# A ten-round search of expert bounds, and moved comparisons, norm and modulation, in a sparse-attention and expert-choice block

## The diff under test

- The search has ten rounds of three bits. The 30 bits of a probability are split into two halves of 15, each held as a float; five rounds search the upper half, then a joined key is formed and five rounds search the lower half. In each round VectorE counts above four candidates and ScalarE sums the signs against three more; one matmul sums all seven over an expert's rows. The multiply for the step goes into the instruction that makes the next candidates.
- The modulation products that are formed by columns are one of six slices instead of four; the modulation by rows comes after the first group's own keys instead of before its first query rows, on TensorE and on ScalarE. The rank of the first group is read from PSUM earlier.
- Between the first two masks of a group VectorE now does the feature comparison of a tile, the statistics of a norm, or the scaling of the second norm; before, these stood behind the second mask. The second norm is spread over two groups (half in each), and that of the third batch is done in the second and third group of the last batch.
- Constants and the end of the modulation are formed in later groups; two loads of x are issued ahead of a store.

```diff
--- before.py
+++ after.py
...
         def norm_group(b):
-            return 1 if b == LAST - 1 else 3
+            return 2 if b == LAST - 1 else 3
...
-                    mod_cols(buf(u)[:, 0, :], 2, 6).then_inc(full_of(u)[0], 1)
+                    mod_cols(buf(u)[:, 0, :], 2, 3).then_inc(full_of(u)[0], 1)
...
                 other_mod()
                 rows("K0", 0)
-                mod_as_rows()
                 rows("Q0", 0)
                 pe.wait_ge(f_ones, 1)
                 zero_rank(0)
                 rows("K1", 0)
                 own_key(0)
+                mod_as_rows()
                 for gi in range(GA):
...
                 load_x(1, 0)
+                load_x(1, 1)
+                load_x(2, 0)
                 sp.wait_ge(f_mod, 1)
                 sp.dma_start(gb_table, mod_rows[:, 2 * D:3 * D]).then_inc(s_tab, 16)
-                load_x(1, 1)
-                load_x(2, 0)
                 store(0)
...
+                for r in range(RND):
+                    unit = float(1 << HALF_BITS) if r < RND // 2 else 1.0
+                    size = unit * (1 << (HALF_BITS - 3 - 3 * (r % (RND // 2))))
+                    for j in range(1, 5):
+                        pool.memset(from_base[:, r, j - 1:j], size * j)
+                    for j in range(5, 8):
+                        pool.memset(from_base[:, r, j - 1:j], unit / 2 - size * j)
+                    pool.memset(by_step[:, r, 0:4], size)
+                    pool.memset(by_step[:, r, 4:7], -size)
+                    pool.memset(by_step[:, r, 7:8], size)
+                pool.memset(from_base[:, :, 7:8], 0.0)
+                pool.memset(sides[:, :], 1.0)
+                pool.memset(need[:, 0:4], float(CAP))
+                pool.memset(need[:, 4:7], float(2 * CAP - N))
+                pool.drain()
+                pool.memset(sides[:, 4:7], -1.0)
...
-                    act.activation(mod_t[:, 2:6, :, :], buf(("MT",))[:, 0, 0:4 * KD * B].rearrange(
-                        "p (j k b) -> p j k b", j=4, k=KD), ACT.Copy).then_inc(free_of(("MT",))[0], 1)
+                    act.activation(mod_t[:, 2, :, :], buf(("MT",))[:, 0, 0:KD * B].rearrange(
...
                 rows("K0", 0)
                 stage_half("Q", 0)
                 rows("Q0", 0)
+                stage_half("K", 1)
+                rows("K1", 0)
+                stage_half("Q", 1)
                 take_mod_rows()
-                stage_half("K", 1)
-                stage_half("Q", 1)
-                rows("K1", 0)
...
                     dve.tensor_reduce(k_max1[:, :], kd[:, 0, RUN:512], AX.X, ALU.max)
+                    m_full(("G", 0))
+                    dve.tensor_scalar(z_rank[:, :], ps[:, 7, 0:P], 15872.0, 2.0 ** -6, ALU.add, ALU.max).then_inc(f_mfree, 1)
                     dve.scalar_tensor_tensor(kb[:, :], k_not[:, 0:P], FAR, kd[:, 0, 0:P], ALU.mult, ALU.add)
                     dve.scalar_tensor_tensor(k_one[:, :, :], kd[:, 0, 0:P].unsqueeze(1).to_broadcast([P, HG, P]), 0.0,
                                              onesz[:, :, :], ALU.is_gt, ALU.mult)
                     dve.drain().then_inc(f_kp, 1)
-                def first_rank():
+                def first_signs():
                     dve.tensor_tensor(k_max1[:, :], k_max1[:, :], mx[:, RUN - 1:RUN], ALU.max)
-                    m_full(("G", 0))
-                    dve.tensor_scalar(z_rank[:, :], ps[:, 7, 0:P], 15872.0, 2.0 ** -6, ALU.add, ALU.max).then_inc(f_mfree, 1)
...
-                def second_norm(b, half):
+                def second_center(b, half):
+                    if half == 0:
+                        dve.wait_ge(f_out, 16 * (b + 1))
+                    for t in range(4 * half, 4 * half + 4):
+                        h = xr[:, t, 0:D]
+                        dve.scalar_tensor_tensor(h, h, mv2[:, t, 0:1], bc[:, D:2 * D], ALU.subtract, ALU.mult)
+
+                def second_scale(b, half):
                     if half == 0:
                         dve.wait_ge(f_rstd2, b + 1)
-                        dve.wait_ge(f_out, 16 * (b + 1))
-                    ts = range(4 * half, 4 * half + 4)
-                    for t in ts:
-                        h = xr[:, t, 0:D]
-                        dve.scalar_tensor_tensor(h, h, mv2[:, t, 0:1], bc[:, D:2 * D], ALU.subtract, ALU.mult)
-                    dve.drain()
-                    for t in ts:
+                    dve.drain()
+                    for t in range(4 * half, 4 * half + 4):
                         h = xr[:, t, 0:D]
                         dve.scalar_tensor_tensor(h, h, rstd2[:, t:t + 1], bc[:, 0:D], ALU.mult, ALU.add).then_inc(f_h2, 1)
...
                     negatives(gi)
+                    half = 1 - norm_group(b - 1) + g if post else -1
+                    if half in (0, 1):
+                        second_center(b - 1, half)
                     if g == 0 and post:
                         gate_weights(b - 1)
                         take_weights(b - 1)
@@ -1464,18 +1483,19 @@
                         gate_weights(b)
                         take_weights(b)
                     mask(gi, 0, 0)
+                    if g == 0 and pre and gi:
+                        norm_stats(b + 1, 0)
+                    if half in (0, 1):
+                        second_scale(b - 1, half)
+                    if tiles:
+                        one_feature(b + 1, t0)
                     mask(gi, 0, 1)
                     if gi == 0:
+                        norm_stats(1, 0)
                         second_half_queries()
+                    if gi == 3:
                         router_constants()
-                        feature_limits(0)
                         finish_mod()
-                    if tiles:
-                        one_feature(b + 1, t0)
-                    if g == 0 and pre:
-                        norm_stats(b + 1, 0)
-                    if post and g == norm_group(b - 1):
-                        second_norm(b - 1, 0)
                     if gi:
                         out_rows_of(gi - 1, 1)
                     if g == 0 and post:
@@ -1488,8 +1508,6 @@
                         normalize(b + 1, 0)
                     if tiles:
                         one_feature(b + 1, t0 + 1)
-                    if post and g == norm_group(b - 1):
-                        second_norm(b - 1, 1)
                     if g == 1 and pre:
                         norm_stats(b + 1, 1)
                     mask(gi, 1, 0)
@@ -1515,6 +1533,8 @@
                         feature_limits(b + 1)
                     if more:
                         losers(n)
+                    if gi == 0:
+                        feature_limits(0)
...
-                for k in range(15):
-                    pe.wait_ge(s_cnt, k + 1)
-                    pe.matmul(ps[:, 2, 0:3], same_b[:, :], cnt[:, :], start=True, stop=True).then_inc(s_tot, 1)
+                for r in range(RND):
+                    pe.wait_ge(s_cnt, r + 1)
+                    pe.wait_ge(s_cnt_a, r + 1)
+                    pe.matmul(ps[:, 2, 0:7], same_b[:, :], cnt[:, :], start=True, stop=True).then_inc(s_tot, 1)
...
+                def counts_above(r):
+                    if r == 0:
+                        act.wait_ge(s_split, 1)
+                    if r == RND // 2:
+                        act.wait_ge(s_key, 1)
+                    if r % (RND // 2):
+                        act.wait_ge(s_cand, r - r // (RND // 2))
+                    keys = upper if r < RND // 2 else key
+                    biases = from_base[:, r, :] if r % (RND // 2) == 0 else cand[:, :]
+                    with nc.allow_low_precision("even sums of up to 256 signs"):
+                        for m in range(3):
+                            act.activation(junk_a[:, m, :], keys[:, :], ACT.Sign, bias=biases[:, 4 + m:5 + m],
+                                           accum_out=cnt[:, 4 + m:5 + m])
+                    act.drain().then_inc(s_cnt_a, 1)
+
+                act.activation(junk_a[:, 0, 0:1], ones_f[:, 0:1], ACT.Sign)
                 act.wait_ge(s_gT, 1)
                 act.activation(gate_q[:, :, :], ps[:, 0, 0:2 * P].rearrange("p (a b) -> p a b", a=2),
                                ACT.Copy).then_inc(s_gq, 1)
+                for r in range(RND):
+                    counts_above(r)
...
+                def upper_bits():
+                    dve.tensor_scalar(bits[:, 0, :], gate_q[:, :, :].rearrange("p a b -> p (a b)").bitcast(U32),
+                                      ((1 << HALF_BITS) - 1) << HALF_BITS, None, ALU.bitwise_and)
+                    dve.drain()
+                    dve.tensor_copy(upper[:, :], bits[:, 0, :])
+                    dve.drain().then_inc(s_split, 1)
+
+                def lower_bits():
+                    dve.tensor_scalar(bits[:, 1, :], gate_q[:, :, :].rearrange("p a b -> p (a b)").bitcast(U32),
+                                      (1 << HALF_BITS) - 1, None, ALU.bitwise_and)
+
+                def lower_values():
```

(110 more changed lines are left out.)

## What the kernel has to compute

```python
mod = (_silu(c) @ wmod).reshape(4, 6, 1, 256)
sa, ca, ga, sb, cb, gb = (mod[:, i] for i in range(6))   # ga, gb: |.| at least 0.25
h = layernorm(x) * (1 + ca) + sa          # x: 4 x 1024 x 256
x = x + ga * attn(h)                      # q, k, v: one feature kept per head of 16; 64 best keys, causal
h = layernorm(x) * (1 + cb) + sb
scores = softmax(h.reshape(4096, 256) @ router_w + router_b)
G, idx = top_k(scores.T, 512)             # 8 experts, each takes its 512 best tokens
h1 = relu(einsum(h[idx], w1) + b1)        # 256 -> 1024
eo = einsum(h1, w2) + b2                  # 1024 -> 256
x = x + gb * zeros.at[idx].add(eo * G)
```

## Baseline

| | us |
|---|---|
| time, median of 3 runs | 1002.69 (997.74 to 1003.65) |
| the profiled execution: time, span | 1005.54, 1003.8 |
| TensorE busy | 843.5 (84%) |
| VectorE busy | 657.2 (65%) |
| ScalarE busy | 454.7 (45%) |
| GpSimd busy | 319.8 (32%) |
| of 698 to 765 us (search and token numbers): TensorE, VectorE busy | 16.07, 53.32 of 67 |
| of 765 us to the end (experts): TensorE busy | 229.53 of 238.8 |

### Profiler output for the unedited kernel

One profiled execution on the slowest core, in us unless ns is written; L12 is line 12 of the kernel. 1 busy time (PEld: TensorE's weight loads), 2 busy tenths in 40 slices (PEclk: granted clock), 3 DMA queues, 4 the chain that ended last, 5 costly groups with the idle time before them and its releaser, 6 DMA issues. The chain is left out here.

```text
span 1003.8 us, 16394 instructions
## 1 busy us (share of the span) xinstructions
PE 843.5 (84%) x6080; PEld 457.7 (46%) x6080; DVE 657.2 (65%) x1507; ACT 454.7 (45%) x572; POOL 319.8 (32%) x466
## 2 busy tenths in 40 slices
PE   6987989899989888989979978882019999999996
PEld 4542444345443344544434524341014677666664
DVE  7768769668769768696785785545886554544441
ACT  2463766764757755567757557641002111222210
POOL 3523424431424502434422302110004333442222
PEclk9878999999999999999999989996558999999998
DMA  4000000001100020200002102003902443342111
GB/s 147 22 1 22 1 22 1 2 2 34 31 22 2 1 65 23 64 2 1 1 1 86 43 1 87 1 22 107 359 0 66 119 120 60 104 121 27 22 22 21
DMA packets 34851, 46.51 MB, mean 46 GB/s; under 512 B 2184, under 2 KB 30928, under 8 KB 34640
## 3 DMA queue, kind: packets, MB, share of 16 engines
q1 hardware_dynamic: 28624, 36.89, 10.9%
q0 software_dynamic: 6144, 8.52, 5.2%
HBM read 32.69 MB, written 12.72 MB: 45 GB/s over the span
## 5 line engine op out<-in xcount | busy, mean ns | idle before, releaser
L944 ACT ACTIVATE p_buf<-ps 128x1024 f32<-128x1024 f32 x288 | 279.4, 1023 | 172.6 <-PE ps L412 154.4
L784 POOL TENSOR_SCALAR_AFFINE_SELECT p_buf<-p_buf 128x512 f32<-128x512 f32 x128 | 101.5, 819 | 316.0 <-ACT p_buf L944 223.4
L442 PE MATMUL ps<-p_buf,vv 128*17 128x512 f32 (+3 forms) x1664 | 153.9, 471 | 8.3 <-POOL p_buf L784 5.6
L412 PE MATMUL ps<-qx,kd 32*128 32x512 f32 (+3 forms) x1280 | 134.3, 511 | 29.2 <-DVE p_buf L1306 14.0
L2142 ACT ACTIVATE h_t<-ps,b_t 128x512 f32<-128x512 f32 x64 | 44.0, 687 | 236.8 <-PE ps L2082 236.8
L1306 DVE SCALAR_TENSOR_TENSOR p_buf<-ps,p_buf 128x1024 f32<-128x1024 f32 x64 | 78.2, 1222 | 81.3 <-PE ps L436 42.8
L2092 PE MATMUL ps<-w_sb,h_t 128*128 128x256 f32 x512 | 112.5, 380 | 0.8 <-ACT h_t L2142 0.8
L2082 PE MATMUL ps<-tok_t,w_sb 128*128 128x512 f32 x256 | 112.7, 598 | 0.0
L2092 PEld LDWEIGHTS ps<-w_sb,h_t 128*128 128x128 f32 x512 | 96.6, 190 | 15.3 <-ACT h_t L2142 1.6
L412 PEld LDWEIGHTS ps<-qx,kd 32*128 32x128 f32 x1280 | 56.6, 188 | 95.0 <-issue 90.4
L355 PE MATMUL ps<-w_t,h_t 128*128 128x512 f32 (+1 forms) x224 | 80.2, 503 | 8.8 <-DVE p_buf L1306 4.6
(11 more groups left out here) (295 smaller groups left out, 1237.8 us busy)
## 6 DMA issues: line engine op xcount, KB each, us to landing
w_sb<-in_L_ffn_w_dram SPq DMA_DIRECT2D x16, 1024.0 KB, 8.6
h_table<-xr SPq DMA_DIRECT2D x3, 1056.0 KB, 4.6
x_in<-in_L_attn_x_dram SPq DMA_DIRECT2D x6, 512.0 KB, 4.0
out_dram<-xr SPq DMA_DIRECT2D x3, 1024.0 KB, 5.2
xr<-in_L_attn_x_dram SPq DMA_DIRECT2D x3, 1024.0 KB, 5.5
h_table<-xr SPq DMA_DIRECT2D x2, 528.0 KB, 3.2
xr<-in_L_attn_x_dram SPq DMA_DIRECT2D x2, 512.0 KB, 5.3
p_buf<-in_L_wmod_dram SPq DMA_DIRECT2D x1, 1024.0 KB, 8.6
```

The lines of the kernel that those rows point to most:

```text
L412: m = pe.matmul(o, key, qx[r, par, t0:t0 + w], start=True, stop=not run)
L442: m = pe.matmul(ps[32 * h:32 * h + HD + 1, 6, o:o + w], vv[:, (gi // NG) % 2, i, HG * (gi % NG) + h, :], p_of(gi, u)[:, h, lo:lo + w], sta ...
L784: m = pool.affine_select(p, p, [[0, HG], [1, P]], ALU.is_ge, 0.0, base=0, channel_multiplier=-1)
L944: act.activation(p_of(gi, u)[:, 2 * a:2 * a + 2, :], buf(w), ACT.Exp, scale=0.25).then_inc(free_of(w)[0], 1)
```

## Forecast, written ahead of the run

It took VectorE to pace the search and TensorE to wait 14.0 us for masks in the groups. From 1002.7 us it subtracted 8.5 (search), 3 (first group) and 1 (groups): about 990 us, range 982 to 997.

## Measured

The kernel now needs 3.2% less time.

| | before | after |
|---|---|---|
| time, median, us | 1001.39 (997.74 to 1003.65, 4 runs) | 969.12 (965.91 to 973.18, 4 runs) |
| ratio after/before | | 0.968 [0.966, 0.971] |
| the profiled execution: time, span, us | 1005.54, 1003.8 | 970.39, 968.7 |
| VectorE busy, us | 657.2 | 647.4 |
| TensorE busy, us | 843.5 | 833.4 |

The kernel became 3.2% faster, about 32 us; forecast were 990 us, with a range from 982 to 997. The profiled execution of before was on the slow side of its runs (1005.5 us; two later sets of before had medians of 999.9 and 999.4 us), so the spans of the two traces differ by 35.1 us, a little more than the times.

What follows compares the result with a forecast made beforehand.

Steps and rivals of the forecast that it cites:

- The search: Search for the experts' bounds: ten rounds of 2.7 us plus 1.5 us for keys, 28.5 us; gain 8 to 9 us.
- everything moved in the groups: Attention groups: work moved between the first two masks fills VectorE's waits, though the second mask may come later; gain 1 us.
- The start: First group: 32 small modulation products (3.97 us of TensorE) ahead of the first key rows become 8; gain about 3 us.
- The slower way: ScalarE's sums cost 1 us each, second mask 0.8 us late in 16 groups; end near 1014 us; slower given 0.04.

## Afterwards

### Why the prediction was wrong in size

**The main cause.** The largest part of the 32 us is the second norm's new place in VectorE's order: half of it in each of two groups, ahead of the first mask and between the first two. With that alone the old kernel went from 999.9 to 986.8 us, 13 us faster (ratio 0.987, interval 0.985 to 0.990). The step that failed is the prediction's term for everything moved in the groups. Its mechanism, work put into time in which VectorE waits, is the one that the runs show, but it was given 1 us without a working. The prediction had read that TensorE, which cannot reuse a place in its ring of scores before VectorE's mask has freed it, waited 14.0 us for masks in six waits, and had not asked in which groups they lay: 4.6 us in group 7, 4.6 in group 11 and 4.9 in group 13, the three groups in which a whole norm stood. Group 7 of the old kernel, VectorE:

```profile
333.92 1.22 DVE L1306 SCALAR_TENSOR_TENSOR p_buf<-ps,p_buf 128x1024 f32<-128x1024 f32 x1 [2.58 <-ACT p_buf L944]
336.63 1.23 DVE L1306 SCALAR_TENSOR_TENSOR p_buf<-ps,p_buf 128x1024 f32<-128x1024 f32 x1 [1.50 <-PE ps L436]
337.78 2.79 DVE L1377 SCALAR_TENSOR_TENSOR xr<-xr,mv,bc 128x256 f32<-128x256 f32 x4
340.64 2.05 DVE L1381 SCALAR_TENSOR_TENSOR xr<-xr,rstd,bc 128x256 f32<-128x256 f32 x4
...
346.98 1.75 DVE L1377 SCALAR_TENSOR_TENSOR xr<-xr,mv,bc 128x256 f32<-128x256 f32 x4
...
350.40 1.21 DVE L1306 SCALAR_TENSOR_TENSOR p_buf<-ps,p_buf 128x1024 f32<-128x1024 f32 x1
```

and of the new one:

```profile
321.66 3.25 DVE L1389 SCALAR_TENSOR_TENSOR xr<-xr,mv,bc 128x256 f32<-128x256 f32 x4
324.83 1.21 DVE L1320 SCALAR_TENSOR_TENSOR p_buf<-ps,p_buf 128x1024 f32<-128x1024 f32 x1
326.13 1.67 DVE L1397 SCALAR_TENSOR_TENSOR xr<-xr,rstd,bc 128x256 f32<-128x256 f32 x4
327.72 1.22 DVE L1320 SCALAR_TENSOR_TENSOR p_buf<-ps,p_buf 128x1024 f32<-128x1024 f32 x1
...
335.28 1.23 DVE L1320 SCALAR_TENSOR_TENSOR p_buf<-ps,p_buf 128x1024 f32<-128x1024 f32 x1 [1.06 <-PE ps L437]
```

In the old order VectorE idles 2.58 and 1.50 us ahead of the first two masks, and then works without a gap through eight tiles of norm and the first key work for the next group. The third mask, and behind it the rest of the key work, comes 16.5 us after the first (333.92 to 350.40). In the new order the idle time carries four tiles, the other four went to the group before, and the third mask comes 10.5 us after the first and now waits for TensorE itself. From the group's first comparison to the third mask it is 19.75 us before and 14.23 us after; from there to the next group's first comparison it is 18.36 us in both. So the whole gain of the group lies ahead of the third mask. It went from 38.11 to 32.59 us, 5.5 us, and the other two norms gave as much (5.5 and 6.0 us). The group that took over the other half stayed at 38.8 to 38.9 us.

Both halves of that move are needed. With the whole norm in one group but between the masks the changed kernel took 981.9 us, since eight tiles (5.21 + 3.43 us) do not fit the idle time and delay the first two masks. Spread over two groups but behind the second mask it took 988.4 us, since the idle time stays empty and six groups get their third mask late.

The Trainium skill, "Perfetto Trace Analysis", section Optimization Strategy, says that a kernel can have several regimes in which the most contended engine changes, and to look for the gaps on that engine within the timestamps of the regime. The trace agrees: over the whole span of the old kernel TensorE is busy 84% and VectorE 65%, but in group 7, from the second mask to the end of the fourth, VectorE was busy 21.35 of 22.13 us and TensorE 16.12, and TensorE waited 4.6 us for masks.

**The search: right, and a little better than forecast.** Forecast were 2.7 us for each of ten rounds and a gain of 8 to 9 us in all. Measured are 2.62 us a round and 9.7 us from the turned probabilities to the first pass behind the search (38.9 to 29.2 us by the traces). ScalarE's sums were put at 0.55 us each and follow each other at about 0.49 us, so VectorE's four counts set the round. No kernel was run with the search alone, but the stage stands by itself in every trace: with the old search it takes 38.9 us, and 39.3 in the old kernel with only the norm changed; with the new one it takes 29.2 us in the changed kernel and in all five of its variations.

**The start: wrong.** The prediction counted three microseconds for 8 small modulation products instead of 32 ahead of the first key rows. They do take less of TensorE (0.95 instead of 3.97 us), but with 32 of them and the old order put back into the changed kernel the time was 970.0 us against 969.1, and the first comparison stood at 58.69 us against 58.74. What is saved there TensorE spends waiting, 1.92 us for query rows to be staged and 2.35 us for VectorE's key work, and then on the rows of the modulation, which now stand directly ahead of the scores. In the five traces with the new start TensorE was busy only 3.7 to 4.2 of the 10 us from 40 to 50 us, the granted clock there was 0.61 to 0.67, and the eight products of the modulation's rows took 3.5 to 4.2 us; with the old start put back it was 1.00, and they took 2.74 us. Whether the emptier start lowers the clock is not shown, since with the old start 0.66 and 0.83 were granted too. The profiled run of before reached this point at 62.85 us, but the kernel with only the norm changed, whose start is the same, reached it at 58.88 us. So that difference was not the order; the granted clock was lower there, as told below. The 3 us brought the forecast nearer to the measured time by luck: without them it would have been 993 us.

**The comparisons between the masks: small.** With the first tile's comparison and the statistics behind the second mask again the kernel took 972.8 us; groups 1, 5 and 9 were 0.7 us longer each. That is 2 us by the groups and at most 4 by the times, whose intervals touch (0.971 to 0.976 of before, and 0.966 to 0.971 for the full change); 1 us was counted for all moved work together. Groups 1 and 5 had got 2.0 and 2.4 us shorter in the traces. Of group 1, 1.3 us came back with group 0's work put back; in group 5 the granted clock was 0.96 before and 1.00 after.

**The slower way did not come.** The prediction's way to a slower end, near 1014 us, asked for 1 us in each of ScalarE's sums and a second mask delayed by 0.8 us in all 16 groups. The sums took half of that. (With 1 us each its own rows give about 4 us a round, 2.65 less four counts of 0.40 plus 3, and not the 3.7 us that it used.) The second mask does come 0.7 us later in group 7, 6.67 us behind the first comparison instead of 5.98, and costs nothing there, since the third comes 5.5 us earlier. Of the groups that work was moved into, group 14 got longer (28.49 to 32.38 us), with half of group 13's norm, and group 3 (28.92 to 31.57 us), with constants and modulation from group 0. With those back in group 0 the time was 969.5 us, so that move gave back about what it gained.

The parts do not add up exactly: 13 us for the norm by the times (17.0 by the groups' lengths in the traces), 9.7 for the search by the traces and 2 to 4 for the comparisons make 25 to 27 of the 32 us, with the norm's 13. In the trace group 0 is another 3.6 us shorter. Putting back its constants alone made it 2.8 us longer, putting back the old start alone 1.8 us; how these two combine was not tried.

### What to carry to other kernels

A long wait that a page gives as a sum over the span should be split by stage before it is priced: here 14 us of waiting were three groups with one overloaded engine, and one row for each of them would have shown it. When an engine works in order and idles ahead of one step while it is late at the next, move work that is ready early into the idle time, and only as much as fits. A share of busy time over the whole span hides a group in which the other engine is the limit.

### What the runs showed of the hardware that was not expected

At the start the granted clock differs from run to run for the same instructions. The old kernel and the old kernel with only the norm changed run the same instructions there, and in both TensorE was busy throughout from 40 to 47.5 us. From 40 to 50 and from 50 to 60 us the granted clock was 0.66 and 0.61 of full speed in the profiled run of the first, and 0.83 and 1.00 in that of the second: the first stood at the lower level (0.50, 1.2 GHz) from 42.5 to 47.5 us and from 52.5 to 60 us, the second at the upper one (1.00, 2.4 GHz) from 47.5 us on. The eight products of the modulation's rows took 5.25 and 4.16 us in these two, and 2.74 us in the changed kernel with the old start, where the clock was 1.00 from 40 to 50 us. The 4 us that the traces show between the starts of the old kernel and the changed one are therefore no gain of the change.
